# Features stored in pairs of samples, feature and pair copies reordered, last quarter in two column tiles

### What does this kernel compute?

```python
e = stack([tbl_t[ids[:, t]] for t in range(26)], axis=1)      # 512 x 26 x 128
combined = concatenate([dense[:, None, :], e], axis=1)        # 512 x 27 x 128
interactions = einsum('bfd,bgd->bfg', combined, combined)     # 27 x 27 per sample
z = concatenate([dense, interactions[:, TRIU_I, TRIU_J]], 1)  # 351 pairs per sample
h = concatenate([z, dense], axis=1)                           # 512 x 607
h = maximum(h @ W_top1 + b_top1, 0)                           # 512 x 512
h = maximum(h @ W_top2 + b_top2, 0)                           # 512 x 256
y = h @ W_top3                                                # 512 x 1
```

### Which lines change?

`feat` is laid out with two samples side by side behind every feature, so that a sample's features lie 8 bytes apart where they lay 2 KB apart; the ids are ordered to fit. The dense features get a tile of their own and a copy into `feat`. Eight quarters are transposed within the selection loop where it was six, their copies are all ScalarE's, and the dense part of layer 1 for block 0 is done in the loop, with three PSUM banks for the selection in place of four. Pair copies are split in tails and heads with other work between them. The last quarter uses two column tiles with 16 groups each, and layer 1 of the last block is done in one piece.

```diff
...
+TRANSPOSES_AT = {i: i - 2 for i in range(2, SEL)}
+DENSE_AFTER = 6
+
+ON_VECTOR = (9, 11, 13, 14)
+
 
 PARTS = [[(0, 4)], [(0, 4)], [(0, 4)], [(0, 3), (3, 1)]]
 
 
 def gram_place(c, quarter):
 
+
     if (c, quarter) == (LAST, QUARTERS - 1):
-        return 1 - c % 2, 0
-    return c % 2, quarter
+        return 1 - c % 2, 0, 2 * GROUPS, Q // 2
+    return c % 2, quarter * GROUPS, GROUPS, Q
+
+
+def wide_of(n):
+
+    return sum((i in ON_VECTOR) == (n in ON_VECTOR) for i in range(n + 1))
...
-        feat = sb("feat", [P, PAD, BATCH])
+
+        feat = sb("feat", [P, BATCH // 2, PAD, 2])
+        dense_t = sb("dense_t", [P, BATCH])
...
-        row_number_ps = ps_l1[1][:, 0, 0:KSEL]
-        sel_bank = [i % 4 for i in range(SEL)]
+
+        sel_bank = [i % 3 for i in range(SEL)]
+        row_number_ps = ps_gram[1][:, 1, 0:KSEL]
...
-            dst = pairs[c % 2][:].rearrange("p k (q u n) -> p k u q n", q=QUARTERS, u=Q)[:, :, :, q0:q0 + quarters]
-            buffer, g0 = gram_place(c, q0)
-            src = ps_gram[buffer][:].rearrange("p b (q n g) -> p g (b q) n", n=GROUPS, g=PAD)[:, :, g0:g0 + quarters]
-            return src, dst
-
-        def tails_out(copy, c, part, samples):
+            buffer, g0, groups, tiles = gram_place(c, q0)
+            s0, s1 = q0 * QS, (q0 + quarters) * QS
+            dst = pairs[c % 2][:, :, s0:s1].rearrange("p k (q u n) -> p k u q n", u=tiles, n=groups)
+            src = ps_gram[buffer][:].rearrange("p b (n g) -> p g (b n)", g=PAD)[:, :, g0:g0 + quarters * groups]
+            return src.rearrange("p g (q n) -> p g q n", n=groups), dst
...
-        def wide_out(copy, c, quarter):
-            s = c * P + quarter * QS
-            dst = feat[:, WIDE_SLOT:WIDE_SLOT + WIDE, s:s + QS]
-            return copy(dst.rearrange("d f (m s) -> d f m s", s=WIDE_S),
-                        ps_wide[quarter % 2][:].rearrange("d m (f s) -> d f m s", s=WIDE_S))
-
-        def wide_of(c, quarter):
-
-            return 2 * c + quarter // 2 + 1
+        def half_of_tiles(c, part, half):
+            tiles = gram_place(c, part[0])[3]
+            return range(half * tiles // 2, (half + 1) * tiles // 2)
+
+        def wide_out(copy, n):
+            s = n * QS // 2
+            dst = feat[:, s:s + QS // 2, WIDE_SLOT:WIDE_SLOT + WIDE, :]
+            return copy(dst.rearrange("d (m s) f v -> d m s (f v)", m=PER_QUARTER),
+                        ps_wide[n % 2][:].rearrange("d m (s g) -> d m s g", s=WIDE_S // 2))
 
...
-            def gram(c, quarter):
-                pe.wait_ge(feat_dve if quarter % 2 else feat_act, wide_of(c, quarter))
-                if c >= 2 and quarter == 0:
-
-                    pe.wait_ge(pairs_act, parts_before(c - 1))
-                    pe.wait_ge(pairs_dve, parts_before(c - 1))
-                buffer, g0 = gram_place(c, quarter)
-                if buffer != c % 2:
-
-                    pe.wait_ge(pairs_act, parts_before(c))
-                    pe.wait_ge(pairs_dve, parts_before(c))
+            def gram(n):
+                c, quarter = divmod(n, QUARTERS)
+                pe.wait_ge(feat_dve if n in ON_VECTOR else feat_act, wide_of(n))
+                buffer, g0, groups, tiles = gram_place(c, quarter)
+                if quarter == 0 and c >= 2 or buffer != c % 2:
+
+                    pe.wait_ge(pairs_act, parts_before(c if buffer != c % 2 else c - 1))
+                    pe.wait_ge(pairs_dve, parts_before(c if buffer != c % 2 else c - 1))
                 banks = ps_gram[buffer][:].rearrange("p b (n g) -> p (b n) g", g=PAD)
-                for n in range(GROUPS):
-                    for j in range(Q):
-                        s = c * P + quarter * QS + j * GROUPS + n
-                        last = nc.tensor.matmul(banks[PAD * j:PAD * (j + 1), g0 * GROUPS + n, FIRST_COLUMN:PAD],
-                                                feat[:, :, s], feat[:, FIRST_COLUMN:PAD, s], start=True, stop=True)
+                for g in range(groups):
+                    for j in range(tiles):
+                        own = feat[:, (n * QS + j * groups + g) // 2, :, g % 2]
+                        last = nc.tensor.matmul(banks[PAD * j:PAD * (j + 1), g0 + g, FIRST_COLUMN:PAD], own,
+                                                own[:, FIRST_COLUMN:PAD], start=True, stop=True)
                 last.then_inc(gram_done, 1)
...
-            def hidden1_pairs(c, n):
-                q0, quarters = PARTS[c][n]
-                s0, s1 = q0 * QS, (q0 + quarters) * QS
-                pe.wait_ge(pairs_dve, parts_before(c) + n + 1)
-                pe.wait_ge(pairs_act, parts_before(c) + n + 1)
+                                     dense_t[:, bass.ts(c, P)], start=(h % 2 == 0), stop=False, skip_group_check=True)
+
+            def hidden1_pairs(c):
+                pe.wait_ge(pairs_dve, parts_before(c + 1))
+                pe.wait_ge(pairs_act, parts_before(c + 1))
                 for h in range(NC1):
                     for k in range(CHUNKS):
-                        last = nc.tensor.matmul(ps_l1[h // 2][:, h % 2, s0:s1], w1_pairs[:, k, h * P:(h + 1) * P],
-                                                pairs[c % 2][:, k, s0:s1], start=False, stop=(k == CHUNKS - 1),
+                        last = nc.tensor.matmul(ps_l1[h // 2][:, h % 2, :], w1_pairs[:, k, h * P:(h + 1) * P],
+                                                pairs[c % 2][:, k, :], start=False, stop=(k == CHUNKS - 1),
                                                 skip_group_check=True)
-                    if s1 == P and h == 1:
+                    if h == 1:
                         last.then_inc(l1_first, 1)
-                    if s1 == P and h == 3:
-                        last.then_inc(l1_second, 1)
+                last.then_inc(l1_second, 1)
...
+                if i == DENSE_AFTER:
+                    pe.wait_ge(w1_dense_sum, 1)
+                    hidden1_dense(0)
+            transposes(8)
 
             pe.wait_ge(sel_feat, SEL)
-            pe.wait_ge(dense_in, 32)
-            for quarter in range(QUARTERS):
-                gram(0, quarter)
-            transposes(2, 0)
-            for quarter in range(QUARTERS):
-                gram(1, quarter)
-            pe.wait_ge(w1_dense_sum, 1)
+            pe.wait_ge(dense_feat, 1)
+            for n in range(8):
+                gram(n)
+            transposes(9)
             pe.wait_ge(w1_in, 16)
+            hidden1_pairs(0)
+            gram(8)
             pe.wait_ge(w2_in, 16)
+            hidden2(0)
+            transposes(10)
+            gram(9)
+            transposes(11)
+            gram(10)
+            hidden1_dense(1)
+            hidden1_pairs(1)
+            gram(11)
+            transposes(12)
+            hidden2(1)
+            transposes(13)
+            gram(12)
+            gram(13)
+            hidden1_dense(2)
+            hidden1_pairs(2)
+            transposes(14)
+            gram(14)
+            hidden2(2)
+            transposes(15)
+            gram(15)
+            hidden1_dense(3)
+            hidden1_pairs(3)
             pe.wait_ge(w3_in, 32)
-            hidden1_dense(0)
...
+                src = ps_sel[i].rearrange("d (s v) -> d s v", v=2)
                 slot = i + 1
                 if slot < REPEATED:
-                    src = ps_sel[i].unsqueeze(1).to_broadcast([P, 2, BATCH])
-                    nc.scalar.copy(feat[:, slot:PAD:SLOTS, :], src).then_inc(sel_feat, 1)
+                    nc.scalar.copy(feat[:, :, slot:PAD:SLOTS, :],
+                                   src.unsqueeze(2).to_broadcast([P, BATCH // 2, 2, 2])).then_inc(sel_feat, 1)
                 else:
-                    nc.scalar.copy(feat[:, slot, :], ps_sel[i]).then_inc(sel_feat, 1)
+                    nc.scalar.copy(feat[:, :, slot, :], src).then_inc(sel_feat, 1)
...
+                if i in TRANSPOSES_AT:
+                    wide_features(TRANSPOSES_AT[i])
+                if i == 0:
+                    act.wait_ge(dense_in, 16)
+                    src = dense_t[:].rearrange("d (s v) -> d s v", v=2)
+                    nc.scalar.copy(feat[:, :, 0:PAD:SLOTS, :],
+                                   src.unsqueeze(2).to_broadcast([P, BATCH // 2, 2, 2])).then_inc(dense_feat, 1)
             selected_features(SEL - 1)
-            wide_features(1, 2)
+            wide_features(8)
             act.wait_ge(b1_in, 16)
-            wide_features(2, 0)
-            pair_products(0, 0)
-            pair_products(1, 0)
+            tails_of(0, 0)
+            heads_of(0, 0)
+            tails_of(1, 0)
             hidden1(0)
-            wide_features(2, 2)
+            heads_of(1, 0)
+            wide_features(10)
             hidden1(1)
-            pair_products(2, 0)
-            wide_features(3, 0)
+            wide_features(12)
+            tails_of(2, 0)
+            heads_of(2, 0)
             hidden1(2)
-            wide_features(3, 2)
-            pair_products(3, 0)
-            pair_products(3, 1)
+            tails_of(3, 0)
```

(127 more changed lines are left out.)

40 lines of the change are left out of this document (removed).

### Where does the old version spend its time?

The page is one execution under the profiler, slowest core; times in us unless marked ns, Lnnn a source line. Parts: engine busy times, 40 slices in busy tenths (PEclk is TensorE's granted clock), DMA queues, the critical chain, the costliest instruction groups (busy, mean ns, idle before and its releaser), DMA issues. The chain is left out here.

```text
span 128.8 us, 3473 instructions
## 1 busy us (share of the span) xinstructions
PE 107.1 (83%) x1484; PEld 91.3 (71%) x1484; DVE 78.6 (61%) x151; ACT 66.6 (52%) x148; POOL 62.9 (49%) x69
## 2 busy tenths in 40 slices
PE   6829999979979899697859999999338979639992
PEld 5417888658658566587759999999228978639981
DVE  1389999999999999530590593401891011996011
ACT  3189599999987977030393931015800036660010
POOL 1878777887878787777878777720000000000000
PEclk9995999999999999999995999999975799995999
DMA  1899986576676994221212122210000000000000
GB/s 55 255 394 377 360 309 190 166 280 189 153 293 191 412 356 144 61 56 51 67 47 66 46 61 60 51 42 0 0 5 5 0 0 0 5 0 0 0 0 1
DMA packets 6670, 15.29 MB, mean 119 GB/s; under 512 B 1792, under 2 KB 2304, under 8 KB 6528
## 3 DMA queue, kind: packets, MB, share of 16 engines
q1 hardware_dynamic: 4608, 10.89, 23.8%
q0 software_dynamic: 2048, 4.20, 11.8%
HBM read 15.08 MB, written 0.00 MB: 117 GB/s over the span
## 5 line engine op out<-in xcount | busy, mean ns | idle before, releaser
L263 POOL DMA_INDIRECT rows<-in_tables,idx x64 | 62.3, 974 | 19.5 <-issue 19.2
L545 DVE TENSOR_TENSOR onehot<-sel_ids,ps_l 128x1536 fp32r<-128x1536 int32 x20 | 34.9, 1742 | 2.5 <-DMA sel_ids<-in_sel_ids 2.5
L358 PE MATMUL ps_gram<-onehot,tbl_hi 128*128 128x512 f32 x80 | 23.9, 427 | 7.1 <-DVE onehot L545 6.9
L295 PE MATMUL ps_gram<-feat 128*32 128x27 f32 x1024 | 20.8, 239 | 9.2 <-DVE feat L216 3.8
L295 PEld LDWEIGHTS ps_gram<-feat 128*32 128x32 f32 x1024 | 19.5, 173 | 11.1 <-DVE feat L216 4.1
L358 PEld LDWEIGHTS ps_gram<-onehot,tbl_hi 128*128 128x128 f32 x80 | 14.4, 197 | 13.7 <-DVE onehot L545 9.2
L314 PE MATMUL ps_l<-pairs,w_pairs 128*128 128x128 f32 (+2 forms) x160 | 20.9, 296 | 2.0 <-DVE pairs L210 2.0
L314 PEld LDWEIGHTS ps_l<-pairs,w_pairs 128*128 128x128 f32 x160 | 20.6, 213 | 2.2 <-DVE pairs L210 2.2
L362 PE MATMUL ps_gram<-onehot,tbl_lo 128*128 128x512 f32 x80 | 20.2, 395 | 0.0
L362 PEld LDWEIGHTS ps_gram<-onehot,tbl_lo 128*128 128x128 f32 x80 | 15.4, 193 | 3.4
L430 ACT ACTIVATE hid_t<-ps_l,b 128x128 f32<-128x128 f32 x8 | 2.5, 363 | 22.8 <-PE ps_l L314 22.8
(11 more groups left out here) (29 smaller groups left out, 65.9 us busy)
## 6 DMA issues: line engine op xcount, KB each, us to landing
sel_tbl<-in_sel_tbl SPq DMA_DIRECT2D x9, 512.0 KB, 3.7
sel_ids<-in_sel_ids SPq DMA_DIRECT2D x10, 256.0 KB, 4.3
rows<-in_tables,idx POOLq DMA_INDIRECT x64, 4.2
w_pairs<-in_w_pairs SPq DMA_DIRECT2D x1, 1024.0 KB, 7.2
sel_tbl<-in_sel_tbl SPq DMA_DIRECT2D x2, 256.0 KB, 4.5
feat<-in_dense_t SPq DMA_DIRECT2D x2, 256.0 KB, 6.7
w_dense<-in_w_dense SPq DMA_DIRECT2D x1, 512.0 KB, 4.6
w<-in_w SPq DMA_DIRECT2D x1, 512.0 KB, 8.4
```

The source lines that it names most:

```text
L263: pool.indirect_dma_start(out=rows[c % 2][:, n, :], out_offset=None, in_=tables_d, in_offset=bass.IndirectOffsetOnAxis(ap=idx[:, col:col + ...
L295: last = nc.tensor.matmul(banks[PAD * j:PAD * (j + 1), g0 * GROUPS + n, FIRST_COLUMN:PAD], feat[:, :, s], feat[:, FIRST_COLUMN:PAD, s], st ...
L358: nc.tensor.matmul(ps_sel[i], tbl_hi[i % 2][:, k, :], onehot[i % 2][:, k, :], start=(k == 0), stop=False)
L545: nc.vector.tensor_tensor(onehot[i % 2][:, k0:k1, :], sel_ids[:, i, :].unsqueeze(1).to_broadcast(shape), row_number_ps[:, k0:k1].unsqueeze ...
```

### How long did it take before?

| what | value |
| --- | --- |
| median of three runs | 134.55 us (130.65 to 135.18) |
| the profiled execution's own time | 130.65 us |
| its span | 128.8 us |
| mean granted TensorE clock | 0.934 |
| busy: TensorE matmul, VectorE, ScalarE, GpSimd | 107.1, 78.6, 66.6, 62.9 us |
| first small matmul (L295) starts | 56.82 us |
| dense matmuls of block 0 (L304) | 1.61 us |
| ScalarE copy of a selected feature, 1024 and 512 elements | 1001 and 584 ns |
| last gather issued on GpSimd | before 90 us |

### What did the forecast say?

Taken to hold the end: the selection loop, TensorE's small matmuls behind it, and pair-product copies delaying blocks 2 and 3. 134.55 - 1 - 2.5 - 6 - 2 = 123, a little less if reads limited; forecast 122 us, range 114 to 130.

### What happened to the run time?

Faster: a run takes 10.8% less time than it did.

The changed kernel takes **117.12 us** (median of 12 runs, 116.44 to 118.27) against 133.06 us (median of 12) before: ratio **0.8925**, 95% interval 0.889 to 0.896. Medians are over all runs of a kernel, ratios over its fast runs alone (a run over 1.5% above the fastest of its kernel is left out). The profiled execution took 117.33 us with a span of 115.5 us at a mean granted clock of 0.926; before it was 130.65, 128.8 and 0.934.

What follows compares the result with a forecast made beforehand.

Steps and rivals of the forecast that it cites:

- selection loop: Loop up to the last selection matmul: VectorE about 1.3 us less, ScalarE some 4 us more and nearly full; counted 1 us.
- small matmuls (layout): TensorE's small matmuls behind the selection loop: scattered reads or instruction issue limits a quarter, not the clock; counted 2.5 us.
- order of copies: Blocks 0 to 3: tails before output, dense matmuls of block 0 in the loop, fewer waits; counted 6 us.
- end (32 pieces of layer 1 in place of 64): Last product of layer 1: starts near 117 instead of 115.03 us, about 5 us long instead of 8.96; saves 2 us.
- The dense matmuls of block 0: Block 0's dense matmuls (1.6 us) moved into the selection loop, counted within the 6 us for order.
- both factors of 0.4 us times sixteen: Small matmuls, if the reads limit them: perhaps 0.4 us off each of sixteen quarters, 6 us; somewhat less than even odds.
- The other side: Selection loop: ScalarE's copies in 8-byte runs take twice as long, some 8 us more; with half the order gain lost, 135 us.

### Why was the prediction right, and where its terms were off?

The forecast was 122 us, between 114 and 130; it came to 117.12. Its direction and its way were right. Its sum was 123 us, 6 us too high, of which 1.5 us is the base: it was counted from 134.55 us, the median of three runs, and twelve runs gave 133.06. The terms came out so (the smaller figure by the ratios, the larger by the medians):

| term | counted | measured |
| --- | --- | --- |
| selection loop | 1 | nothing clear of the spread |
| small matmuls (layout) | 2.5 | 2.0 to 2.6 |
| order of copies | 6 | 3.7 to 4.8 around block 2; about 2.3 in block 3, read from a trace |
| end (32 pieces of layer 1 in place of 64) | 2 | 3.0 to 4.0 |
| in all | 11.5 | 14.3 to 15.9, of which 2 to 3 us have no term |

**The main cause.** The largest part of the gain is the order in which VectorE and ScalarE do their copies. Before, VectorE did block 1's output ahead of block 2's tails, waited idle for layer 2 of block 1, and did the feature copy that TensorE needed last; TensorE stood 2.61 us for that copy, behind 2.25 us of waiting for ScalarE's. With only this order put back around block 2, the changed kernel took 121.91 instead of 117.12 us (ratio to the kernel before 0.921 instead of 0.8925, so 4.8 us by the medians and 3.7 by the ratios). By itself that is not clearly more than the end is worth (the intervals are 0.909 to 0.932 and 0.905 to 0.925). What makes order the largest part is the same order in block 3: with layout, order around block 2 and end all put back the kernel took 128.08 us against 132.75 before, and in its trace the tails of block 3 start at 107.36 instead of 110.62 us and layer 1 of block 3 at 112.70 instead of 115.03. These 2.3 us were read from traces and not run by themselves.

**The dense matmuls of block 0.** 1.6 of the 6 us for order were counted for moving them into the loop. Little of it is left: layer 1 of block 0 starts 2.0 us earlier (70.08 against 72.03 us), but ends only 0.8 us earlier, for it now lies in part in a stretch of low clock and takes 4.90 instead of 3.74 us. And with the old order around block 2 TensorE waits there for VectorE all the same: in the kernel with layout, order and end put back, layer 1 of block 2 ends at 104.7 us, as before the change. So the term of 6 us came out near its size with one part missing and the order worth more than counted; that is partly luck.

**The end.** Counted 2 us, for 32 pieces of layer 1 in place of 64 after a later start. With the old end put back the kernel took 121.11 us, 3.0 (ratios) to 4.0 us (medians) more. The pieces are as counted: 3.84 us for 32 and 7.59 for 64, nearly all at the full clock. What was missed is that the clock is part of the term: in the kernel before the 64 pieces took 8.96 us with part of them at the low clock, in the changed one the 32 took 5.46 us in one profile and 3.84 in two other kernels' after the same idle time.

**The small matmuls.** The prediction held that the clock did not limit a quarter of them (1.35 us at the clock of 0.50, 1.33 at full), left open whether the reads 2 KB apart or the issue did, and counted 2.5 us. It is the reads for a quarter by itself: 1.34 us with the old layout, 0.77 with a sample's features 8 bytes apart, in otherwise the same kernel. The Trainium skill, page "SBUF — State Buffer", in its section "Door 1: The DMA port swizzle (why `[64,N]` ≈ `[32,N]`)", says that accesses run at full bandwidth when at least two in a row hit the same line of 16 bytes; this case's traces agree in direction, since 8-byte steps hit twice and 2 KB steps never, but no run here tries other distances. It is the supply of instructions for the eight quarters in a row: they took 12.8 us before (without the transposes among them) and 12.7 us after, and 12.5 us in the changed kernel with slow reads. So both factors of 0.4 us times sixteen were wrong: it is 0.57 us each, and only on the quarters behind the eighth. Undoing the layout alone cost 2.1 us, and adding it alone to the kernel before brought 2.6 us (ratio 0.982, 0.975 to 0.988). That the 2.5 us counted is so near is luck: it was a mean of two cases, reads or issue, and each holds for one half of the quarters.

**The selection loop.** Counted 1 us, it brought at most 0.2 us (last selection matmul 55.82 against 56.02 us), less than kernels with the same loop differ by. VectorE lost its three feature copies, but it is busy 5.90 of 6 us and ScalarE 5.94: the work moved from one full engine to one that had no room either.

**The other side.** The worst case was ScalarE's copies in runs of 8 bytes at twice the time. They took 1.08 us instead of 1.00 for 1024 elements and 0.60 instead of 0.58 for 512.

**What ate the faster matmuls.** TensorE's instructions for the eight quarters arrive no faster than about 128 matmuls with their 128 weight loads every 3.7 to 4.0 us (starts at 61.26, 64.99 and 68.99 us), each group 2.2 to 2.5 us behind the start of a 16 KB packet in the queue that the profile names "instruction" (58.8, 62.7 and 66.7 us). Eight dense matmuls put into the middle, 1.88 us of work, left the end of the string where it was (69.14 against 69.24 us). The kernel with them there was 2.5 us faster all the same (114.57 us). In its profile the clock fell to 0.50 earlier, from 61.4 to 65 us instead of 65.7 to 72.5, inside the string where it costs nothing, and layer 1 of block 0 took 3.74 instead of 4.90 us; that and the transposes ahead of it are 1.5 us, and the rest came at the end, where the clock fell in one profile and not in the other. The Trainium skill, page "Runtime: NRT & Kernel Launch", section "Instruction fetch mechanics", says that an engine's instructions are fetched in blocks of 256 and that crossing a block's end is mostly hidden. The steps of 256 and the packets of 16 KB agree with the trace; hidden they are not here, with 4.3 us of idle time in front of small matmuls.

### What carries over to other kernels?

Where an engine's program is fixed, look for an operation that waits ahead of one that is ready: an output or an activation behind a long chain belongs behind the copies that another engine waits for. When a group of instructions is made faster, see first whether it is repeated many hundred times in a row, for then the supply of instructions may set its pace, and the room that is left is for a few long matmuls. Look then where the clock is low: in such a string it cost nothing, behind it 1.2 us. Splitting a product to start it earlier doubles its pieces, and pays only if the earlier start is longer than the time of the pieces added.

### What did the runs show of the hardware that was not expected?

- A row of 512 small matmuls with their weight loads took 12.5 and 13.7 us with the reads 2 KB apart (1.34 us for a quarter of 64 by itself) and 12.6 to 13.0 us with those 8 bytes apart (0.76 us). TensorE idles between groups of 128, and in four traces each group behind a gap starts 2.2 to 2.9 us behind the start of a 16 KB packet of instructions.
- With the reads 8 bytes apart a quarter is not steady: it took 0.76 us at best at the full clock, but also 1.01 us there (at 74.91 us in the changed kernel), and 1.07 us at the clock of 0.50 (at 94.58 us with the old order around block 2). With the scattered reads it was 1.33 us at the full clock and 1.35 us at 0.50. What makes the 1.01 us is not shown.
- Where a low clock falls decides what it costs. Low from 61.4 to 65 us, inside a string that waits for its instructions, it left the string's end where it was; low from 65.7 to 72.5 us it made the 32 matmuls behind the string take 4.90 instead of 3.74 us.
